# First self-attention of a two-layer decoder: input read transposed, load stage removed, projections and outputs placed anew

## What was changed

The load stage is removed. The host also hands over the input transposed; it is read in four pieces of 256 tokens into the place of the residual rows and split from there, and the rows themselves are read over it afterwards. Value tiles 4 to 7 come after the first three projected tiles. Projection steps are spread at five per unit; the rotating work is placed by tile within the unit. The values of a unit are multiplied one unit later. The first four output tiles are turned, multiplied and (three of them) added during the last two units, and the norm's steps are placed by hand behind them. Output weights are split one unit earlier; the router's and the gates' inputs are loaded and split here.

```diff
-def phase_load(c, route):   # the whole stage, and its call
...
+    ADD_AT = [(N - 2, 3), (N - 1, 0), (N - 1, 3)]
...
+    def made(u):
+        if u <= 0:
+            return tiles(u)
+        return tiles(u)[-1:] + (tiles(u + 1)[:1] if u % REP == REP - 1 else [])
+    MADE_AT = (QT - 1, 2, 1, 0, 0)
+    KEPT_AT = (2, 1, 0, 0, 0)
+    def made_at(u, qt):
+        return [n for n in made(u) if MADE_AT[n % (REP + 1)] == qt]
+    def kept_at(u, qt):
+        return [n for n in made(u) if KEPT_AT[n % (REP + 1)] == qt]
+    def steps(u):
+        first = (REP + 1) * u + 4 * KD
+        due = [divmod(i, KD) for i in range(first, first + REP + 1) if i < KD * N * (REP + 1) // REP]
+        return [due[0:1], due[1:2], due[2:3], due[3:]]
...
# SyncE: loads
+            def turned_input(i):
+                part = slice(i * PIECE, (i + 1) * PIECE)
+                sp.dma_start(xT[:, :, part], c.inp["xT"][:, part].rearrange("(k p) t -> p k t", p=P)).then_inc(xt_in[i], 16)
+            turned_input(0)
             sp.dma_start(wv32[:], ...).then_inc(wv_in, 16)
+            turned_input(1)
             load(0)
             for to, name in ((cos, "c_cos"), (sin, "c_sin"), (mask, "c_mask0")):
                 sp.dma_start(to[:], c.inp[name]).then_inc(const_in, 16)
+            sp.dma_start(c.ident[:], c.inp["c_ident"]).then_inc(ident_in, 16)
+            turned_input(2)
+            turned_input(3)
+            c.route.load(sp)
+            for gate in c.gates:
+                gate.load(sp)
...
+            sp.wait_ge(x_parts, QT)
+            sp.dma_start(c.X[:], c.inp["x"].rearrange("(t p) d -> p t d", p=P)).then_inc(x_in, 16)
# TensorE
-            for t in range(NT):
...
-            for n in tiles(0) + tiles(1) + tiles(2):
...
+            for t in range(QT):
+                value_tile(t)
+            for n in range(3):
+                whole(n)
+            for t in range(QT, NT):
+                value_tile(t)
+            whole(3)
             for u in range(N):
-                chunks = [(n, k) for n in tiles(u + 3) for k in range(KD)]
-                each = len(chunks) // QT
                 for qt in range(QT):
                     scores(u, qt)
                     if u > 0 and qt < NTU:
                         turn(u - 1, qt)
-                    for n, k in chunks[each * qt:each * (qt + 1)]:
+                    for n, k in steps(u)[qt]:
                         project(n, k)
-                if u > 0:
-                    values(u - 1)
+                    if qt == 0 and u > 1:
+                        values(u - 2)
+                    if u >= N - 2:
+                        t = 2 * (u - N + 2) + qt % 2
+                        (turn_z if qt < 2 else output)(t)
+            values(N - 2)
             for j in range(NTU):
                 turn(N - 1, j)
-            turn_z(0)
-            turn_z(1)
             values(N - 1)
-            for t in range(NT):
+            for t in (QT, QT + 1):
+                turn_z(t)
+            for t in range(2):
+                norm.turn(pe, t)
+            for t in range(QT, NT):
                 output(t)
                 if t + 2 < NT:
                     turn_z(t + 2)
-                norm.pe_step(pe, t)
-            norm.late(norm.pe_step, pe)
+                norm.turn(pe, t - 2)
+            for t in range(NT - 2, NT):
+                norm.turn(pe, t)
# ScalarE: before the units
+            turned_input(0)
+            turned_input(1)
...
+            for n in range(2):
+                halves(n)
+            turned_input(2)
+            turned_input(3)
+            for n in range(2):
+                rotated(n)
+            halves(2)
# ScalarE: in the units
-                    for n in tiles(u + 1) if qt == 0 else ():
+                    for n in kept_at(u + 1, qt):
                         rotated(n)
                     if u > 0 and qt < NTU:
                         turned(u - 1, qt)
-                    for n in tiles(u + 2) if qt == 0 else ():
+                    for n in made_at(u + 2, qt):
                         halves(n)
+                    if u >= N - 2 and qt < 2:
+                        z_part(2 * (u - N + 2) + qt)
# VectorE: in the units
-                    for n in tiles(u + 2) if qt == 0 else ():
+                    for n in made_at(u + 2, qt):
                         cosines(n)
-                    if u > 1 and qt == 0:
+                    if u > 1 and qt == 1:
                         outputs(u - 2)
+                    if u >= N - 2 and qt in (1, 2):
+                        z_part(2 * (u - N + 2) + qt - 1)
+                    if (u, qt) in ADD_AT:
+                        add(ADD_AT.index((u, qt)))
...
-                if u == N - 3:
+                if u == N - 4:
                     output_weights()
# host
+        "xT": v["x"].reshape(B * S, D).T,
```

More of the change, by code:

```diff
@@ L258, in store @@
             sp.wait_ge(self.stored, 16 * NT)
-def phase_load(c, route):
[L263 to L272, removed]
-            for t in range(NT):
[L274 to L282, removed]
-                norm.pe_step(pe, t)
[L285 to L299, removed]
 class GateInput:
@@ L2153, in phase_attn0 @@
         zeroed, rows_cleared = sem("zeroed"), sem("rows_cleared")
+        xt_in, x_parts, x_hi = [sem(f"xt{i}_in") for i in range(QT)], sem("x_parts"), sem("x_hi")
+        x_in, ident_in, ident_done = sem("x_in"), sem("ident_in"), sem("ident_done")
+        xT = c.X[:].rearrange("p t d -> p (t d)").rearrange("p (k t) -> p k t", k=KD)
+        PIECE = B * S // QT
         norm = Norm(c, ctx, lambda t: (added, t + 1), (4, 5), **end)
@@ L2157, in phase_attn0, with z_turn_bank, output_bank @@
         z_bank = c.PS[:, Z_BANK, 0:QT * VW].rearrange("p (q e) -> p q e", q=QT)
+        def z_turn_bank(t):
+            return 0 if t < QT else 2 + t % 2
+        def output_bank(t):
+            return 1 if t < QT else t % 2
         def score_bank(u, qt):
@@ L2202, in _ @@
             for u in range(-2, N):
-                for n in tiles(u + 1):
+                for n in made(u + 1):
                     low(n)
-                for n in tiles(u + 2):
+                for n in made(u + 2):
                     rotate(n)
@@ L2259, in turn_z @@
                     pe.wait_ge(z_out, N - REP)
-                    pe.wait_ge(max_done, QT * N)
+                    pe.wait_ge(a_half, 2 * N * (REP + 1) // REP)
                 if t == QT:
                     pe.wait_ge(z_out, N)
-                need(pe, zt_lo, t - 1)
+                    pe.wait_ge(max_done, QT * N)
+                need(pe, zt_lo, t if t < QT else t - 1)
                 for k in range(KD):
-                    last = pe.transpose(c.PS[:, 2 + t % 2, k * P:(k + 1) * P], Z[:, t, k * P:(k + 1) * P], c.ident[:])
+                    last = pe.transpose(c.PS[:, z_turn_bank(t), k * P:(k + 1) * P], Z[:, t, k * P:(k + 1) * P], c.ident[:])
                 last.then_inc(zt_done, 1)
@@ L2269, in output, with value_tile @@
                 pe.wait_ge(zt_lo, t + 1)
-                need(pe, added, t - 1)
+                need(pe, added, t if t < QT else t - 1)
                 for k in range(KD):
                     tok = slice(t * P, (t + 1) * P)
-                    last = products(pe, c.PS[:, t % 2, :], (ZTh[:, k, tok], ZTl[:, k, tok]), (woh[:, k, :], wol[:, k, :]),
+                    last = products(pe, c.PS[:, output_bank(t), :], (ZTh[:, k, tok], ZTl[:, k, tok]), (woh[:, k, :], wol[:, k, :]),
                                     start=(k == 0), stop=(k == KD - 1))
                 last.then_inc(o_done, 1)
-            pe.wait_ge(wv_lo, 1)
-            for t in range(NT):
+            def value_tile(t):
+                pe.wait_ge(x_parts, t * P // PIECE + 1)
                 need(pe, v_lo, t - 3)
@@ L2284, in _, with whole @@
                 last.then_inc(v_done, 1)
-            for n in tiles(0) + tiles(1) + tiles(2):
+            def whole(n):
                 for k in range(KD):
                     project(n, k)
+            pe.wait_ge(wv_lo, 1)
+            for t in range(QT):
[5 more added lines that the diff above has]
+            whole(3)
             pe.wait_ge(v_lo, NT)
+            pe.wait_ge(ident_in, 16)
             pe.wait_ge(ones_done, 2)
             for u in range(N):
-                chunks = [(n, k) for n in tiles(u + 3) for k in range(KD)]
-                each = len(chunks) // QT
                 for qt in range(QT):
@@ L2342, in turned, with turned_input, value_part @@
                                      ACT.Copy, scale=PS_).then_inc(pt_hi, 1)
-            act.wait_ge(ones_done, 2)
-            for t in range(NT):
+            def turned_input(i):
+                part = (slice(None), slice(None), slice(i * PIECE, (i + 1) * PIECE))
+                act.wait_ge(xt_in[i], 16)
+                nc.scalar.activation(c.XTh[part], xT[part], ACT.Copy, scale=XS).then_inc(x_hi, 1)
+            def value_part(t):
                 act.wait_ge(v_done, t + 1)
@@ L2348, in _, with z_part @@
```

(102 more changed lines are left out.)

## The program it belongs to

```python
q = apply_rope((x @ wq).reshape(B, S, 16, 128), cos, sin)
k = apply_rope((x @ wk).reshape(B, S, 4, 128), cos, sin)
v = (x @ wv).reshape(B, S, 4, 32)
k, v = repeat(k, 4), repeat(v, 4)
scores = einsum('bhqd,bhkd->bhqk', q, k) / sqrt(128) + mask
out = einsum('bhqk,bhkd->bhqd', softmax(scores), v)
x = layernorm(x + out.reshape(B, S, 512) @ wo)
```

## The kernel as it stood

| | before |
|---|---|
| median of 3 runs | 2146.45 us |
| profiled execution | 2146.88 us |
| span of its trace | 2145.1 us |
| PE (TensorE matmul) busy | 1937.0 us, 90% |
| DVE (VectorE) busy | 1336.0 us, 62% |
| ACT (ScalarE) busy | 1085.6 us, 51% |
| POOL (GpSimd) busy | 634.5 us, 30% |
| mean granted TensorE clock | 0.946 |

### Its profile

One profiled execution on the slowest core, in us unless ns is written; L12 is line 12 of the kernel. 1 busy time (PEld: TensorE's weight loads), 2 busy tenths in 40 slices (PEclk: granted clock), 3 DMA queues, 4 the chain that ended last, 5 costly groups with the idle time before them and its releaser, 6 DMA issues. The chain is left out here.

```text
span 2145.1 us, 36095 instructions
## 1 busy us (share of the span) xinstructions
PE 1937.0 (90%) x12856; PEld 1194.0 (56%) x12856; DVE 1336.0 (62%) x2583; ACT 1085.6 (51%) x2139; POOL 634.5 (30%) x558
## 2 busy tenths in 40 slices
PE   7888876989999999998999999998888877899998
PEld 4555543457887788864545445454456552455553
DVE  4666565457566656675848567477889946545333
ACT  4666654234333433354726356375589993344333
POOL 3555511014333333302101001010466750223220
PEclk8999997989999999999999999999689958999999
DMA  4000003401111011115110010001700004566533
GB/s 145 26 26 2 1 1 123 144 26 50 50 49 49 25 50 49 44 47 134 40 40 22 19 42 17 1 1 39 166 3 2 3 2 150 176 190 182 122 71 94
DMA packets 101178, 129.87 MB, mean 61 GB/s; under 512 B 8312, under 2 KB 59640, under 8 KB 101008
## 3 DMA queue, kind: packets, MB, share of 16 engines
q1 hardware_dynamic: 94304, 112.10, 16.9%
q0 software_dynamic: 6720, 15.73, 3.8%
HBM read 101.73 MB, written 22.87 MB: 58 GB/s over the span
## 5 line engine op out<-in xcount | busy, mean ns | idle before, releaser
L1154 POOL TENSOR_TENSOR wl<-stage,wh 128x512 fp32r<-128x512 f32 x80 | 116.0, 1475 | 272.1 <-DVE wh L1149 272.1
L2797 POOL TENSOR_TENSOR PTl<-P,PTh 128x512 f16<-128x512 f32 (+2 forms) x160 | 148.7, 937 | 124.6 <-ACT PTh L2921 122.1
L77 PE MATMUL PS<-XTh,wh 128*128 128x512 f16 x416 | 161.1, 387 | 24.3 <-ACT t L2320 19.0
L1740 POOL TENSOR_TENSOR Zl<-z,Zh 128x512 f16<-128x512 f32 x32 | 51.1, 1598 | 427.9 <-ACT Zh L1903 427.9
L2920 ACT ACTIVATE P<-PS 128x512 f32<-128x512 f32 (+3 forms) x256 | 144.2, 563 | 46.3 <-PE PS L2865 43.2
L78 PE MATMUL PS<-XTl,wh 128*128 128x512 f16 x416 | 160.5, 386 | 0.0
L79 PE MATMUL PS<-XTh,wl 128*128 128x512 f16 x416 | 160.4, 386 | 0.0
L2921 ACT ACTIVATE PTh<-PS 128x512 f16<-128x512 f32 (+3 forms) x256 | 145.9, 570 | 0.0
L2937 DVE TENSOR_REDUCE M<-PS 128x1 f32<-128x640 f32 (+3 forms) x128 | 127.0, 1011 | 4.4 <-PE PS L2849 4.4
L1392 ACT ACTIVATE h<-PS,bup 128x512 f32<-128x512 f32 x64 | 44.0, 688 | 147.3 <-PE PS L79 146.5
L2865 PE MATMUL PS<-QS,KS 98*128 98x512 f16 (+3 forms) x256 | 101.1, 396 | 18.4 <-ACT PTh L2921 14.2
(11 more groups left out here) (379 smaller groups left out, 5948.5 us busy)
## 6 DMA issues: line engine op xcount, KB each, us to landing
stage<-in_ffn_W SPq DMA_DIRECT2D x18, 1024.0 KB, 5.3
stage<-in_ffn_Wg SPq DMA_DIRECT2D x9, 1024.0 KB, 5.3
stage<-in_ffn_Wup SPq DMA_DIRECT2D x16, 512.0 KB, 3.9
stage<-in_ffn_Wdn SPq DMA_DIRECT2D x16, 512.0 KB, 3.8
wq<-in_attn_wq SPq DMA_DIRECT2D x4, 1024.0 KB, 6.0
C<-in_ctx SPq DMA_DIRECT2D x8, 512.0 KB, 8.6
stage<-in_ffn_Wsw SPq DMA_DIRECT2D x16, 256.0 KB, 3.4
stage<-in_attn_WV SPq DMA_DIRECT2D x16, 256.0 KB, 4.3
```

Source lines behind the costliest of these rows:

```text
L77: pe.matmul(out, a[0], b[0], start=start, stop=False, skip_group_check=True)
L1154: self.c.nc.gpsimd.tensor_tensor(self.piece(self.low[q], ch), self.piece(self.stage, ch), plain(self.piece(self.high[q], ch)), ALU.subtrac ...
L2797: ops.tensor_tensor(PTl[:, (CT * n + kt) % RING, cols], P32[:, (CT * n + kt) % SLOTS, cols], PTh[:, (CT * n + kt) % RING, cols], ALU.subtr ...
```

## Timing with the edit

Run time went down by 1.8%.

| | before | after |
|---|---|---|
| median | 2145.29 us (4 runs) | 2108.53 us (4 runs, 2103.76 to 2109.9) |
| ratio after to before | | 0.9821, 95% interval 0.9802 to 0.984 |
| profiled execution | 2146.88 us | 2107.33 us |
| span of its trace | 2145.1 us | 2105.6 us |
| mean granted TensorE clock | 0.946 | 0.954 |

A forecast was written before the change was run, and what follows sets the result against it. The prediction took TensorE's waits to hold up the units, with VectorE and ScalarE near their limits after the change. Opening 9, units 22 and end 10 us sum to 41 us, 2146 to 2105 us, range 2083 to 2126 us.

The forecast's parts named there:

- The units are bound by TensorE's waits, and even projections remove them: In the 32 units, TensorE waits 19.0 us for ScalarE to free projection banks; five projection steps per unit target this.
- VectorE and ScalarE come near their limits, so only 22 of 36 us of waits go: In the 32 units, these two engines' limits let the change gain 22 us, not 36: 7.2 us a unit.
- Later values remove a wait of their own: In the 32 units, TensorE waits 16.8 us for low probabilities ahead of the values; values one unit later target this.
- Ten microseconds leave the end: Behind the units, eight output tiles take 20 us; moving half into the last two units was counted as 10 us gained.
- Nine microseconds leave the opening: Before the units, sharing one load queue and dropping TensorE's turning ends the first rotation's loads earlier: 9 us gained.

## Looking back

### Why the prediction came out right, and which of its terms were wrong

The forecast was 2105 us and the kernel took 2108.5 us, 1.8% less than before. The main cause is the even spread of the projections over the units, together with the rotating work that follows them: with the spread kept and only the values put back where they were, the kernel took 2110.9 us; with the spread undone as well, it took 2150.1 us. That the sum came out is luck: two errors of opposite sign, +14 us in the units and -12 us in the end, met.

*The units are bound by TensorE's waits, and even projections remove them: right, but a term was missing.* The forecast took 22 us from the 32 units; the traces show 36.4 us in units 0 to 28 alone. Of these, 22.6 us are idle time of TensorE (32.3 to 9.7 us: length less busy time), almost the forecast number. The other 13.8 us are busy time (199.9 to 186.1 us, of which 0.8 us only moved to later units), and for that the forecast had no term. In 24 units in the middle, which lost 30.9 us (193.7 to 162.9 us), the same matmuls were busy 166.0 and then 156.3 us. Most of those 9.7 us are the clock: six units waited 2.7 us for ScalarE each, and two of them then ran at a granted clock of 1.00 and took 9.3 us, three at a mean of 0.84 (10.6 to 10.9 us) and one at 0.72 (12.2 us), with the same 3.2 us idle in all six. Added up, the four are 7.6 us longer than at 1.00; the cause of the remaining 2.1 us is open. With the even units the clock stays at 1.00. The page "TensorE: Matmul & The Clock Gate" of the Trainium skill, section "What's actually happening", says that a gate switches the array between 1.2 and 2.4 GHz by how busy it has been of late. The trace agrees in that the mean clock over these 24 units is 1.00 where 6.6 us are idle, and 0.94 to 0.96 in the three kernels with uneven units, where 22 to 28 us are idle.

*VectorE and ScalarE come near their limits, so only 22 of 36 us of waits go: the size held, the reason is not shown.* In those 24 units ScalarE is busy 128.1 of 162.9 us and VectorE 121.3, 79% and 74%, as long as before the change (128.2 and 119.8 us), while TensorE reaches 96%. TensorE stayed the limit. The wait for ScalarE went whole; what is left are 5.9 us for the low probabilities from VectorE, 1.7 us in each of three units. Whether VectorE's speed or the order of its work sets these was not tried.

*Later values remove a wait of their own: true only without the other measure.* Undone alone they cost 2.4 us by the medians, inside the interval. With the projections uneven they are worth 23 us (2150.1 to 2127.0 us), of which the traces show 14.0 us in the 24 units. In the units they take 0.58 us from 8.20, but 0.03 us from 6.81. With even projections TensorE waits 5.9 us for the low probabilities in the 24 units with the values early, and 5.9 us with them late, only at another place.

*Ten microseconds leave the end: wrong, and this step failed outright.* The forecast moved half of the output tiles into the last two units, which have no projections, and let 2 us come back as longer units. Against the kernel with the end alone put back, 12.7 us did leave behind the last value product (37.6 to 24.9 us), but 16.5 us came back ahead of it (16.4 to 32.9 us). The room was not there: of those 16.4 us TensorE was idle 3.6 us, and the tiles kept it busy 11.1 us longer. An estimate from these figures: with no idle time left at all, the new end would have won 5 us over the old one. To this came four waits of 1.6 to 1.8 us, 6.9 us in all, for VectorE to empty the single bank that turned tiles share and the single bank that outputs share. With the end alone put back in the old order the kernel took 2101.0 us, 7.6 us less than with the change (ratios to the kernel before 0.9781 and 0.9821, intervals apart); its trace shows 3.7 us of that in the end, 62.4 against 66.1 us, and 2.5 us in the opening, which is the same program in both. How much of the difference in time belongs to the end is therefore open between these; that the new end does not help is shown. The reason of the four waits is read from the trace alone: in one of them VectorE began to empty the full bank 1.5 us after the last product, behind two other steps in its order. Neither a second bank for the moved tiles nor another order on VectorE was tried. The page "Perfetto Trace Analysis" of the Trainium skill, section "Matmuls", asks that independent groups of matmuls rotate through different banks, so that emptying one overlaps with the next group. The moved tiles do not rotate; no run here shows what rotating them would give.

*Nine microseconds leave the opening: right to the first scores, but it did not show in the time.* The forecast gave no working for the nine. TensorE's first value product moved from 18.37 to 7.88 us, but the first scores only from 39.7 to 33.1 us; by the order of the program the last two quarters of the input, the values of the second sequence and the rotated tiles stand in between. In four other traces with this opening the first scores start at 30.6 to 31.1 us, a gain of 8.6 to 9.1 us. Yet with the units alone put back as they were, opening and end still changed, the kernel took 2150.1 us, no less than before the change (ratio 1.0011). In its trace the opening's 8.9 us are used up by units 0 to 28 (4.7 us longer), the end (3.8 us) and the unchanged stages behind (4.9 us). The opening alone was not put back, so what it is worth in time is open.

### What to carry to other kernels

Before a wait is priced, look at the length of single loop turns: here two long ones in every four gave away that the work was uneven, and spreading it won both the waits and the clock behind them. Two measures that remove different waits of one engine cover for each other, so undo them singly and together before giving either its share. Before work is moved into a stretch, count the engine's idle time there: here 11.1 us of matmuls went into 3.6 us. Then look at who empties the buffers and where that stands in its order; one bank between producer and reader, emptied late, added 6.9 us of waits.

### What the runs showed of the hardware that was not expected

The same wait had a different price each time. In one trace of the kernel before, six units waited 2.7 us for ScalarE; two went on at a granted clock of 1.00, three at a mean of 0.84 and one at 0.72, which made them 1.3 to 2.9 us longer. In the kernel with even projections and later values both undone, whose units have the same order and the same waits, all six ran at 0.84 or 0.72, and the 24 units took 196.8 us and not 193.7. Over the 24 units the lower clock cost the kernel before 7.6 us, a quarter of the 30.9 us gained there. The stages behind, the same program in all six kernels, took from 1806.7 to 1814.2 us in their traces, and the opening of the same program varied by 2.5 us.
